# A quantised feed-forward stage whose weights are loaded, summed, rounded and clipped in four pieces, with the first inputs quantised meanwhile

## The edit

Both weights are loaded, summed, rounded and clipped in four pieces of 128 x 2048, each piece with its own semaphore or count. The four partial sums of a matrix are added by one more small VectorE instruction. On VectorE the order becomes: tile 0, w1's scale, w1's clipping, tile 1, w2's scale, w2's clipping, tile 1's last scale. On ScalarE: w1's sums, w1's roundings, tile 0's transposed copy, w2's sums, w2's roundings, tile 0's gelu. On TensorE the transposes of tile 0 come ahead of w1's sum, and w2's sum comes behind the first product of tile 0. The loop over the tiles is as before.

```diff
--- before.py
+++ after.py
@@ -1134,7 +1134,7 @@
         identb = st.sb("identb", [P, P], BF16)
         ones = st.sb("ones", [P, P])
         minus_half = st.sb("minus_half", [P, 1])
-        absum = st.sb("absum", [P, 2])
+        absum = st.sb("absum", [P, 2 * KD])
         wscale = st.sb("wscale", [P, 2])
         winv = st.sb("winv", [P, 2])
         wout = st.sb("wout", [P, 2])
@@ -1164,7 +1164,9 @@
         h_bank = [st.bank(f"h_{i}") for i in range(HB)]
         y_bank = st.bank("y_b")
 
-        w1_in, w2_in, b_in, x_in_s, xres_in, stored = (st.sem(s) for s in ("w1_in", "w2_in", "b_in", "x_in", "xres_in", "stored"))
+        b_in, x_in_s, xres_in, stored = (st.sem(s) for s in ("b_in", "x_in", "xres_in", "stored"))
+        w1_in = [st.sem(f"w1_in{c}") for c in range(KD)]
+        w2_in = [st.sem(f"w2_in{c}") for c in range(KD)]
         consts, made = st.sem("consts"), st.sem("made")
         w1_sum, w2_sum, w_total, w_ready = (st.sem(s) for s in ("w1_sum", "w2_sum", "w_total", "w_ready"))
         chain_s, var_ready, rstd_ready, x_used = (st.sem(s) for s in ("chain", "var_ready", "rstd_ready", "x_used"))
@@ -1177,6 +1179,9 @@
         diag_ready = st.sem("diag_ready")
         winv_ready, w_rounded = st.sem("winv_ready"), st.sem("w_rounded")
         HALVES = (slice(0, F // 2), slice(F // 2, F))
+        PIECE = KF // KD
+        w1_parts = [(w1f[:, c:c + 1, :], w1q[:, c:c + 1, :]) for c in range(KD)]
+        w2_parts = [(w2f[:, c * PIECE:(c + 1) * PIECE, :], w2q[:, c * PIECE:(c + 1) * PIECE, :]) for c in range(KD)]
         block = st.block()
 
         def over_batches(eng, body, ahead=2):
@@ -1194,8 +1199,11 @@
         def _(sp):
             sp.sem_inc(stored, 16)
             sp.dma_start(x[:, :], x_in[0]).then_inc(x_in_s, 16)
-            sp.dma_start(w1f[:, :, :], w1_t.rearrange("(k p) n -> p k n", p=P)).then_inc(w1_in, 16)
-            sp.dma_start(w2f[:, :, :], w2_t.rearrange("(k p) n -> p k n", p=P)).then_inc(w2_in, 16)
+            for c in range(KD):
+                sp.dma_start(w1f[:, c, :], w1_t[c * P:(c + 1) * P, :]).then_inc(w1_in[c], 16)
+            for c in range(KD):
+                rows = slice(c * PIECE * P, (c + 1) * PIECE * P)
+                sp.dma_start(w2_parts[c][0], w2_t[rows, :].rearrange("(k p) n -> p k n", p=P)).then_inc(w2_in[c], 16)
             sp.dma_start(b1_bc[:, :], b1.unsqueeze(0).broadcast_to([P, F])).then_inc(b_in, 16)
             sp.dma_start(b2_bc[:, :], b2.unsqueeze(0).broadcast_to([P, D])).then_inc(b_in, 16)
 
@@ -1252,18 +1260,16 @@
 
                 col = slice(i, i + 1)
                 dve.wait_ge(w_total, i + 1)
-                ch.link(dve.tensor_scalar(wscale[:, col], y_bank[:, col], 1.0 / (D * F), 1e-8, ALU.mult, ALU.max))
+                ch.link(dve.tensor_reduce(wscale[:, col], y_bank[:, i * KD:(i + 1) * KD], AX.X, ALU.add))
+                ch.link(dve.tensor_scalar(wscale[:, col], wscale[:, col], 1.0 / (D * F), 1e-8, ALU.mult, ALU.max))
                 dve.reciprocal(winv[:, col], wscale[:, col]).then_inc(winv_ready, 1)
                 ch.link(dve.tensor_scalar(wout[:, col], wscale[:, col], 1.0 / 127.0, None, ALU.mult))
 
-            def ternary(i, w, q):
-
-                dve.wait_ge(w_rounded, i + 1)
-                ch.link(dve.tensor_scalar(w[:, :, :], w[:, :, :], ROUND + 1, ROUND - 1, ALU.min, ALU.max))
-                dve.tensor_scalar(q[:, :, :], w[:, :, :], -ROUND, None, ALU.add).then_inc(w_ready, 1)
-
-            weight_scale(0)
-            ternary(0, w1f, w1q)
+            def ternary(i, parts):
+                for c, (w, q) in enumerate(parts):
+                    dve.wait_ge(w_rounded, i * KD + (c + 1))
+                    ch.link(dve.tensor_scalar(w, w, ROUND + 1, ROUND - 1, ALU.min, ALU.max))
+                    dve.tensor_scalar(q, w, -ROUND, None, ALU.add).then_inc(w_ready, 1)
 
             def norm_moments(src_stats, moments, veps):
 
@@ -1294,12 +1300,14 @@
                 ch.link(dve.tensor_scalar(xn[:, :], xn[:, :], f_mom[:, 0, 0:1], f_rstd[:, 0:1], ALU.subtract, ALU.mult))
                 ch.link(dve.tensor_reduce(scal1[:, 0:1], xn[:, :], AX.X, ALU.max, apply_absolute_value=True))
 
-            def round_front(n=None):
+            def quantise_front(n=None):
                 ch.link(scales(scal1))
                 ch.link(dve.tensor_scalar(xn[:, :], xn[:, :], scal1[:, 2:3], ROUND, ALU.mult, ALU.add))
                 if n is not None:
                     dve.wait_ge(h_done, n * HB)
                 dve.tensor_scalar(q1[:, :], xn[:, :], -ROUND, None, ALU.add).then_inc(q1_ready, 1)
+
+            def bias_diagonal():
                 dve.tensor_scalar(diag[:, :], ident[:, :], scal1[:, 2:3], winv[:, 0:1], ALU.mult, ALU.mult).then_inc(diag_ready, 1)
 
             def front_scale(n=None):
@@ -1336,15 +1344,22 @@
                 dve.wait_ge(t2_done, 2 * b + 1)
                 dve.tensor_copy(q2T[:, 0:KF // 2, :].rearrange("p k n -> p (k n)"), t2_bank[0][:, :]).then_inc(t2_copied, 1)
 
-            for n in range(2):
-                first_norm_statistics(n)
-                first_norm(n, 2 * n + 1)
-                second_norm(2 * n + 2)
-                round_front(n or None)
-                front_scale(n or None)
-                if n == 0:
-                    weight_scale(1)
-            ternary(1, w2f, w2q)
+            first_norm_statistics(0)
+            first_norm(0, 1)
+            second_norm(2)
+            quantise_front()
+            weight_scale(0)
+            bias_diagonal()
+            front_scale()
+            ternary(0, w1_parts)
+            first_norm_statistics(1)
+            first_norm(1, 3)
+            second_norm(4)
+            quantise_front(1)
+            bias_diagonal()
+            weight_scale(1)
+            ternary(1, w2_parts)
+            front_scale(1)
             before = ch.n
 
             def output(b):
@@ -1370,7 +1385,8 @@
                 back_magnitude(b)
                 if ahead:
                     second_norm(norm + 3)
-                    round_front(b + 2)
+                    quantise_front(b + 2)
+                    bias_diagonal()
                 back_round(b)
                 if ahead:
                     front_scale(b + 2)
@@ -1392,20 +1408,19 @@
 
         @block.scalar
         def _(act):
-            def magnitudes(i, loaded, w, scratch, summed):
-
-                act.wait_ge(loaded, 16)
-                act.activation(scratch[:, :, :], w[:, :, :], ACT.Abs, accum_out=absum[:, i:i + 1]).then_inc(summed, 1)
-
-            def round_weights(i, w):
+            def magnitudes(i, loaded, parts, summed):
+                for c, (w, scratch) in enumerate(parts):
+                    act.wait_ge(loaded[c], 16)
+                    act.activation(scratch, w, ACT.Abs, accum_out=absum[:, i * KD + c:i * KD + (c + 1)]).then_inc(summed, 1)
+
+            def round_weights(i, parts):
                 act.wait_ge(consts, 5)
                 act.wait_ge(winv_ready, i + 1)
-                act.activation(w[:, :, :], w[:, :, :], ACT.Identity, bias=round_c[:, :],
-                               scale=winv[:, i:i + 1]).then_inc(w_rounded, 1)
-
-            magnitudes(0, w1_in, w1f, w1q, w1_sum)
-            round_weights(0, w1f)
-            magnitudes(1, w2_in, w2f, w2q, w2_sum)
+                for w, _ in parts:
+                    act.activation(w, w, ACT.Identity, bias=round_c[:, :], scale=winv[:, i:i + 1]).then_inc(w_rounded, 1)
+
+            magnitudes(0, w1_in, w1_parts, w1_sum)
+            round_weights(0, w1_parts)
 
             def q1T_out(n):
                 act.wait_ge(t1_done, n + 1)
@@ -1424,7 +1439,8 @@
                 act.copy(q2T[:, KF // 2:KF, :].rearrange("p k n -> p (k n)"), t2_bank[1][:, :]).then_inc(t2_copied_a, 1)
 
             q1T_out(0)
-            round_weights(1, w2f)
+            magnitudes(1, w2_in, w2_parts, w2_sum)
+            round_weights(1, w2_parts)
             gelu(0, True)
             q1T_out(1)
 
@@ -1454,9 +1470,11 @@
                 pe.sem_inc(credited, 1)
             pe.sem_inc(q2_ready, 2)
             pe.wait_ge(consts, 5)
-            for i, summed in enumerate((w1_sum, w2_sum)):
-                pe.wait_ge(summed, 1)
-                pe.matmul(y_bank[:, i:i + 1], ones[:, :], absum[:, i:i + 1], start=True, stop=True).then_inc(w_total, 1)
+
+            def weight_total(i, summed):
+                cols = slice(i * KD, (i + 1) * KD)
+                pe.wait_ge(summed, KD)
+                pe.matmul(y_bank[:, cols], ones[:, :], absum[:, cols], start=True, stop=True).then_inc(w_total, 1)
 
             def front_transposed(n, first=False):
                 pe.wait_ge(q1_ready, n + 1)
@@ -1481,13 +1499,16 @@
                                         start=False, stop=k == KD - 1)
                     ins.then_inc(h_done, 1)
 
+            front_transposed(0, True)
+            weight_total(0, w1_sum)
             pe.wait_ge(b_in, 32)
-            for n in range(2):
-                front_transposed(n, n == 0)
```

(13 more changed lines are left out.)

## The computation

```python
def _weight_quant(w):
    scale = jnp.clip(jnp.mean(jnp.abs(w)), EPS_W)          # one scale for the whole matrix
    return jnp.clip(jnp.round(w / scale), -1, 1) * scale   # ternary weights

def _activation_quant(x):
    scale = 127.0 / jnp.clip(jnp.max(jnp.abs(x), axis=-1, keepdims=True), EPS_ACT)
    return jnp.clip(jnp.round(x * scale), -128, 127) / scale

def _bitlinear(x, w, b):
    xq = _activation_quant(_layer_norm(x))
    return jnp.einsum('bsd,fd->bsf', xq, _weight_quant(w)) + b

h = _bitlinear(x, w1, b1)                      # 512 -> 2048; x has had a layer norm already
h = jax.nn.gelu(h, approximate=False)
return _bitlinear(h, w2, b2)                   # 2048 -> 512
# x = x + this
```

## Where the time went without the edit

| what | value |
|---|---|
| time, median of 3 runs (lowest to highest) | 3400.06 us (3399.01 to 3401.53) |
| the profiled execution: its own time, its span | 3403.49 us, 3401.8 us |
| busy: PE, DVE, ACT, POOL | 3014.5, 2115.3, 1739.4, 1559.0 us |
| first instruction of this stage | 1294.40 us |
| one 128 x 2048 activation on ScalarE (L1434) | 2.10 us |
| gelu of tile 0 with its table load (L1420) | 1347.42 to 1351.14 us |
| last matmul of the first product, tile 0 (L1480) | ends 1348.07 us |
| first tile's quantising on VectorE (L1281 to L1302) | 1331.92 to 1338.94 us |

### Profiler output for the unedited kernel

How to read it: one execution, slowest core, us unless ns; L and a number is a source line. 1 busy time by engine, 2 the same in 40 slices (tenths; PEclk the granted TensorE clock), 3 DMA queues, 4 the chain that set the end, 5 groups by cost and what they waited for, 6 DMA issues and landing times. The chain is left out here.

```text
span 3401.8 us, 54336 instructions
## 1 busy us (share of the span) xinstructions
PE 3014.5 (89%) x17744; PEld 2189.0 (64%) x17844; DVE 2115.3 (62%) x4069; ACT 1739.4 (51%) x4719; POOL 1559.0 (46%) x1101
## 2 busy tenths in 40 slices
PE   7997999999999993777799898898997899869999
PEld 6775555555556551333677777787776777757777
DVE  5444777777777763887577767767675666542221
ACT  4444666766667664454445444445443777631111
POOL 2222555555555550111477777677786444400000
PEclk9998999999999997899899999999998999979999
DMA  2111000000000003111422322322322211131000
GB/s 87 38 61 41 7 25 12 25 12 25 12 14 23 12 13 130 40 46 41 149 78 87 137 72 88 127 86 86 111 87 84 82 52 52 38 138 37 37 25 13
DMA packets 76091, 198.33 MB, mean 58 GB/s; under 512 B 5792, under 2 KB 7328, under 8 KB 72736
## 3 DMA queue, kind: packets, MB, share of 16 engines
q1 hardware_dynamic: 75936, 196.27, 16.9%
HBM read 162.56 MB, written 33.69 MB: 58 GB/s over the span
## 5 line engine op out<-in xcount | busy, mean ns | idle before, releaser
L1689 POOL TENSOR_TENSOR sb_terms<-sb_terms 128x1040 f32<-128x1040 f32 (+2 forms) x160 | 615.8, 3849 | 249.7 <-DVE sb_terms L1772 242.1
L815 POOL TENSOR_TENSOR ma_probs<-ma_probs,ma_rsum 128x512 f32<-128x512 f32 x512 | 523.8, 1042 | 401.4 <-DVE ma_rsum L835 399.4
L829 DVE TENSOR_REDUCE ma_negmax<-ma_scores 128x1 f32<-128x512 f32 x512 | 342.9, 675 | 136.5 <-PE ma_scores L1024 136.1
L925 ACT ACTIVATE ma_probs<-ma_scores,ma_negmax 128x512 f32<-128x512 f32 x512 | 360.1, 703 | 47.6 <-DVE ma_negmax L829 47.5
L1772 DVE TENSOR_SCALAR sb_terms<-sb_idx,sb_table 128x520 f32<-128x520 int32 x512 | 352.9, 760 | 42.7 <-DMA sb_idx<-in_tm_indices 42.7
L1034 PE MATMUL ma_work<-ma_ident,ma_probs 128*128 128x128 f32 x2048 | 270.9, 276 | 23.1 <-POOL ma_probs L815 16.3
L1034 PEld LDWEIGHTS ma_work<-ma_ident,ma_probs 128*128 128x128 f32 x2048 | 233.6, 141 | 81.5 <-ACT ma_probsT L954 39.2
L1968 PE MATMUL sb_ring<-sb_xnT_high,sb_w_high 128*128 128x512 f32 x512 | 211.5, 413 | 36.2 <-DVE sb_w_low L1729 34.7
L1045 PE MATMUL ma_obank<-ma_probsT,ma_v 128*64 128x512 f32 x1024 | 233.8, 598 | 1.5 <-DVE ma_oT_low L854 1.5
L1968 PE MATMUL sb_ring<-sb_xnT_high,sb_w_low 128*128 128x512 f32 x512 | 206.7, 404 | 0.0
L1968 PE MATMUL sb_ring<-sb_xnT_low,sb_w_high 128*128 128x512 f32 x512 | 206.6, 403 | 0.0
(11 more groups left out here) (378 smaller groups left out, 7708.2 us busy)
## 6 DMA issues: line engine op xcount, KB each, us to landing
sb_w_raw<-in_sb_packs SPq DMA_DIRECT2D x66, 768.0 KB, 4.7
sb_wv_raw<-in_sb_w_quads SPq DMA_DIRECT2D x16, 1024.0 KB, 6.5
sb_idx<-in_tm_indices SPq DMA_DIRECT2D x32, 260.0 KB, 5.1
looked_up<-sb_found SPq DMA_DIRECT2D x32, 260.0 KB, 5.1
tm_row_low<-looked_up SPq DMA_DIRECT2D x5, 1040.0 KB, 12.1
sa_x<-in_x SPq DMA_DIRECT2D x4, 1024.0 KB, 9.4
sa_xres<-in_x SPq DMA_DIRECT2D x4, 1024.0 KB, 7.5
stream<-sa_y SPq DMA_DIRECT2D x4, 1024.0 KB, 5.1
```

The source lines that it names most:

```text
L815: pool.tensor_tensor(probs[:, r, :], probs[:, r, :], rsum[:, r:r + 1].broadcast_to([P, D]), ALU.mult).then_inc(probs_ready, 1)
L829: dve.tensor_reduce(negmax[:, u % KEPT:u % KEPT + 1], scores[u % RING][:, :], AX.X, ALU.max, negate=True).then_inc(negmax_ready, 1)
L925: act.activation(probs[:, r, :], scores[u % RING][:, :], ACT.Exp, bias=negmax[:, r:r + 1], accum_out=sums[:, r:r + 1]).then_inc(exps_ready, 1)
L1689: pool.tensor_tensor(out, left, right, ALU.add).then_inc(sums_made, 1)
```

## Timing with the edit

Faster: a run takes 0.53% less time than it did.

| | before | changed |
|---|---|---|
| time, median of 6 runs | 3400.63 us | 3384.32 us |
| lowest to highest | 3399.01 to 3406.20 us | 3382.06 to 3385.24 us |
| the profiled execution, its span | 3401.8 us | 3380.7 us |
| this stage in that span, first instruction to the next stage's | 329.4 us | 313.1 us |
| first instruction of the stage to the first statistics of tile 0 | 65.7 us | 50.1 us |

The ratio of changed to before is 0.9947, with a 95% interval of 0.9937 to 0.9958: the change makes the kernel 16 us faster. The page of the changed kernel shows nearly the same busy time as before; the gain is in idle time. (`...` marks lines left out, here and in the code.)

The account below looks back on a forecast made before the run. The serial chain ahead of the loop was taken to bound the gain, with the bias loads binding after the change; tile 0's statistics start 16.2 us earlier, summed as 3400.1 - 16.1 = 3384 us, range 3380 to 3389.

Parts of the forecast that it names:

- the strongest way to the other side: Loop: worse alignment of engines and TensorE's clock, 1.1 us per tile over 16 tiles, about 3402 us; slower by over 0.2%: 0.02.
- w1's sum would end 2 us after the last landing: Ahead of the loop: w1 lands at about 1307.4, its sum in pieces ends at 1309.5 instead of 1314.6.
- w1 would stop binding and the bias loads would bind: Ahead of the loop: w1 ternary by about 1322 instead of 1332; b2 lands at 1321.8, first product ends 1330.5, not 1348.1.
- VectorE would wait for the first product before it wrote tile 1's q1: Ahead of the loop: VectorE, busy with tile 1, waits for the product at 1330.5, writes q1, makes w2's scale: 1332.
- Every step from the biases on: b2 lands 1321.8, product ends 1330.5, w2's scale 1332, roundings end 1339.8, gelu 1343.5, clipping about 1343, statistics start 1343.9.
- The price of a piece: w2's four roundings 7.8 us in pieces against 7.22 whole; VectorE's rounding-overlapped clipping of w1 2.3 us a piece.
- 16.2 us for the loop start and 16.1 in the sum: Tile 0's statistics start at 1343.9 instead of 1360.10, 16.2 us earlier; the sum takes 3400.1 - 16.1 = 3384.
- mostly in slack: Tile 1's bias matmuls, after a longer TensorE pause at the lower clock, may delay its gelu by half a microsecond.

## Review

### Why the prediction was right

The forecast was 3384 us and the measured median 3384.32; the range was 3380 to 3389.

**The main cause.** Ahead of the loop over tiles the stage was a chain in which ScalarE, TensorE and VectorE took turns, and the change moved the start of the loop from 65.7 to 50.1 us after the stage's first instruction. The loop behind it kept its length: from the first to the last tile's output scale 240.4 us against 241.3. What the forecast named as the strongest way to the other side, a loop 1.1 us longer per tile, did not appear. The stage as a whole became 16.3 us shorter in the profile, and the medians differ by 16.3 us.

**Where the gain comes from.** Clipping and casting w2 on VectorE had run alone, behind tile 0's gelu; now it runs beside w2's rounding on ScalarE and ends 0.1 us after the gelu. With only that undone in the changed kernel, the loop started at 59.4 us: 9.3 us of the 15.6 us hang on it. That kernel took 3395.42 us, 6.8 us less than the kernel before in the same series (3402.26 us), while the whole change takes off 16.3 us. The other 6.3 us stand in that kernel's timeline: its gelu ended 49.6 us into the stage, 7.1 us earlier than before, and eight short clipping passes took 0.8 us more than two long ones.

**The gelu comes earlier by the pieces, and not by the new order.** w1 is summed while it lands and clipped while it is rounded, so everything behind it moves forward. With the four pieces in the old order w2's rounding started 36.5 us into the stage and the gelu ended at 48.3 us; with whole matrices in the new order it was 45.3 and 56.3 us, hardly less than the 45.8 and 56.7 us before. The changed kernel has 38.2 and 50.0 us, 1.7 us later than the pieces alone. In its order w2's sum is added up on TensorE behind the first product, and w2's scale is made on VectorE behind tile 1's quantised input (q1), which waits for that product; so ScalarE had w2's sum complete 32.4 us into the stage and then waited 5.81 us for the scale. What the new order buys is VectorE's time: tile 0 is quantised beside the loads and tile 1 ahead of w2's scale, so VectorE is free to clip w2 while ScalarE rounds it. With the pieces in the old order VectorE was quantising tile 1 just then.

**Pieces and order need each other.** Whole matrices in the new order started the loop at 61.6 us (3398.29 us in all), four pieces in the old order at 58.0 us (3392.46 us). Alone they are worth 4.1 and 7.7 us at the loop start, together 15.6. The other 3.7 us are, as the timelines read, the overlap that only exists with both: without pieces w2's clipping cannot start before its rounding has ended, wherever it stands in VectorE's order, and without the order the pieces of w2 wait, ready, for the gelu to end. The times alone would not show it: they give 4.0, 9.8 and 16.3 us, and the difference of 2.5 us is within their intervals. It rests on one trace of each kernel.

**Step by step.** That w1's sum would end 2 us after the last landing came out to 0.1 us. That w1 would stop binding and the bias loads would bind held: TensorE's bias matmuls waited 12.46 us for that load and started when it had landed. w1 was ternary at that same moment, 28.1 us into the stage, 5 us before the first product could use it. But the next limit was near, which the forecast did not name: tile 1's input landed at 28.7 us, and its quantising was 1.82 us ahead of the product. With the biases loaded ahead of w2 the loop started only 0.74 us earlier, as tile 1's load then landed 1.04 us later and set the pace (one trace of each). That VectorE would wait for the first product before it wrote tile 1's q1 held, with 1.82 us.

**What was mis-sized.** Every step from the biases on came 0.6 to 0.9 us later than forecast. The biases let TensorE start 28.1 us into the stage and not 27.4 (27.8 in the kernel with w2's clipping put back, whose loads are the same, so a part of this is variation). The price of a piece was taken too low: four roundings took 8.05 us (forecast 7.8, whole 7.21), and two clipping passes over a piece 2.40 us (forecast 2.3). So each further rounding cost (8.05 - 7.21) / 3 = 0.28 us. Eight clipping passes alone, with w2's clipping put back, took 9.67 us from the first's start to the last's end, and the two long ones before 8.88: (9.67 - 8.88) / 6 = 0.13 us for each further pass. The forecast's own terms also differ by 0.1 us, 16.2 us for the loop start and 16.1 in the sum. The Trainium skill, in "VectorE: DVE Perf Modes", the section on the TRN2 errata, says that operations of VectorE and ScalarE that read SBUF pay a fixed extra latency per instruction; the trace agrees in kind. An estimate from its 224 cycles at 1.2 GHz would be 0.19 us for ScalarE; the measured 0.28 decides. The loop start moved 15.6 us and not 16.2, and the loop gave back what this lost: the rest of the loop was 0.9 us shorter in the profiled run. But from the first to the last output scale six kernels with the same loop took 239.5 to 242.1 us, so that is luck and no effect of the change. The total was hit more exactly than its terms deserved.

**TensorE's clock.** The forecast had tile 1's bias matmuls at the lower clock after a longer pause, for half a microsecond mostly in slack. They took 6.22 us after 12.29 us of waiting, where before they took 3.67 us after 2.22 us of waiting. Their line before, a window inside them before, and two windows in the changed kernel (a window has its start and end, its length, the busy time of each engine with its instructions, PEclk, DMA share, GB/s):

```profile
1351.28 3.67 PE L1474 MATMUL bm_h<-bm_b_bc,bm_diag 128*128 128x512 f32 x8 [2.22 <-ACT bm_h L1420]
```

```profile
core 0: us, PE busy (x) PEld busy (x) DVE busy (x) ACT busy (x) POOL busy (x), PEclk, DMA share, GB/s
1351.28:1354.80 3.52, 3.52 (x9) 1.51 (x10) 3.52 (x2) 0.34 (x1) 0.00 (x0) 1.00 0.00 0
```

```profile
core 0: us, PE busy (x) PEld busy (x) DVE busy (x) ACT busy (x) POOL busy (x), PEclk, DMA share, GB/s
1326.80:1330.50 3.70, 3.70 (x19) 1.85 (x17) 1.76 (x6) 0.00 (x0) 0.00 (x0) 1.00 0.26 71
1343.73:1349.70 5.97, 5.97 (x8) 2.44 (x9) 5.29 (x17) 2.03 (x2) 1.10 (x2) 0.57 0.00 0
```

PEclk, the granted clock, is 1.00 in the first, the 2.4 GHz level, and also in the changed kernel's window from 1326.80, where the product followed the bias matmuls at once. It is 0.57 from 1343.73: the 1.2 GHz level for most of that window. "TensorE: Matmul & The Clock Gate" of the Trainium skill, in Part 1 on the clock gate, has an idle array fall to 1.2 GHz; these windows agree. The gelu of tile 1 then waited 0.84 us for its first product, and from the first statistics to the first output scale took 13.7 us instead of 13.5: the cost was at most 0.3 us, and the forecast's "mostly in slack" held.

**What stays open.** How the 3.7 us that need both parts divide between w1 and w2 was not measured. Two next steps were not run: tile 1's input loaded ahead of the weights, and w2's scale made as soon as its sum is complete, for which ScalarE waits 5.81 us in the changed kernel. What either would gain is not shown.

### What to carry to other kernels

In a serial start-up, lay out each engine's queue with times: a step that runs alone while another engine's results for it are ready is gain, and cutting work in pieces overlaps it with its consumer only if the consumer's place in its engine's order lets it begin at the first piece. A new order can cost something elsewhere: here it made VectorE free at the right time and brought w2's scale 1.7 us later than the pieces alone. Before crediting such an overlap in full, look for what lands last, here the bias loads behind 8 MB of weights in one queue, and for the next limit behind that. Every further piece has its own price, here 0.28 us for a further rounding on ScalarE and 0.13 us for a further pass on VectorE.

### What the runs showed of the hardware that was not expected

The bias loads moved ahead of w2 and landed early, but with that move tile 1's load, behind w2, landed 1.04 us later into the stage (12.8 us from issue to landing in the changed kernel, 13.8 us then), with the same bytes in the queue; it is one trace of each, and they do not show why. And doing the bias matmuls early had a price: TensorE then waited 4.42 us for w1's clipping, and the product behind that wait took 5.96 us for 15 recorded matmuls, at a granted clock of 0.56, instead of 3.62 us for 16 at 1.00.
